# Storing pairwise products in twelve exact transfers in place of two of all partitions

### What does this kernel compute?

```python
e = jnp.stack([tbl_0[ids[:, 0]], ..., tbl_25[ids[:, 25]]], axis=1)        # (2048, 26, 128)
combined = jnp.concatenate([dense[:, None, :], e], axis=1)                # (2048, 27, 128)
interactions = jnp.einsum('bnd,bmd->bnm', combined, combined)
z = jnp.concatenate([dense, interactions[:, _TRIU_I, _TRIU_J]], axis=1)
h = jnp.concatenate([z, dense], axis=1)                                   # (2048, 607)
h = jnp.maximum(h @ W_top1 + b_top1, 0.0)                                 # 512
h = jnp.maximum(h @ W_top2 + b_top2, 0.0)                                 # 256
y = h @ W_top3                                                            # 1
```

### What was edited?

Each of the four runs is stored by three transfers: partitions 0 to 13 with columns 1 to 26, partitions 14 to 26 with columns 15 to 26, and partitions 14 to 26 with the 13 repeated columns. The waits on the stores count 12 transfers in place of 2.

```diff
+STORES = ((0, CIRCLE + 1, 1, NF, 1),
+          (CIRCLE + 1, NF, CIRCLE + 2, NF, CIRCLE + 2),
+          (CIRCLE + 1, NF, NF, WIDE, 0))
...
             into = into.rearrange("(p w) s -> p w s", w=WIDE)
-            eng.dma_start(into[:, 0:NF, :], products).then_inc(stored, 16)
-            eng.dma_start(into[:, NF:WIDE, :], products[:, 0:CIRCLE, :]).then_inc(stored, 16)
+            for run in range(RUNS):
+                for n0, n1, w0, w1_, m0 in STORES:
+                    rows_of = slice(run * TILE + n0, run * TILE + n1)
+                    eng.dma_start(into[rows_of, w0:w1_, :], products[rows_of, m0:m0 + w1_ - w0, :]).then_inc(stored, 16)
...
             def load(u):
-                sp.wait_ge(gram_stored, 32 * (u + 1))
+                sp.wait_ge(gram_stored, 16 * RUNS * len(STORES) * (u + 1))
```

More of the change, by code:

```diff
@@ L282, in _ @@
             store_products(sp, last_scratch[0], last_gram[0], first_half_stored)
-            sp.wait_ge(first_half_stored, 32)
+            sp.wait_ge(first_half_stored, 16 * RUNS * len(STORES))
             sp.wait_ge(sum_ready, sum_no["H", NU - 2, O1 - 1] + 1)
@@ L286, in _ @@
                 load_last(sp, 0, c, (0, 1), first_half_loaded[0])
-            sp.wait_ge(last_stored, 32)
+            sp.wait_ge(last_stored, 16 * RUNS * len(STORES))
             for c in range(ZCH):
@@ L315, in _ @@
                         ).then_inc(rows_loaded[j % 2][k], 16)
-            pool.wait_ge(first_half_stored, 32)
+            pool.wait_ge(first_half_stored, 16 * RUNS * len(STORES))
             pool.wait_ge(sum_ready, sum_no["H", NU - 2, O1 - 1] + 1)
@@ L321, in _ @@
                 load_last(pool, 0, c, (2, 3), first_half_loaded[1])
-            pool.wait_ge(last_stored, 32)
+            pool.wait_ge(last_stored, 16 * RUNS * len(STORES))
             for c in range(ZCH):
@@ L472, in take_products @@
             if u > 0 and a == 0:
-                eng.wait_ge(gram_stored, 32 * u)
+                eng.wait_ge(gram_stored, 16 * RUNS * len(STORES) * u)
             into = last_gram[a][:, :, b * GQ:(b + 1) * GQ]
```

### Where does the old version spend its time?

The page is one execution under the profiler, slowest core; times in us unless marked ns, Lnnn a source line. Parts: engine busy times, 40 slices in busy tenths (PEclk is TensorE's granted clock), DMA queues, the critical chain, the costliest instruction groups (busy, mean ns, idle before and its releaser), DMA issues.

```text
span 384.5 us, 13667 instructions
## 1 busy us (share of the span) xinstructions
PE 349.6 (91%) x6212; PEld 322.5 (84%) x6212; DVE 234.3 (61%) x220; ACT 178.8 (47%) x261; POOL 243.7 (63%) x259
## 2 busy tenths in 40 slices
PE   0766699999999999999999999999999999957897
PEld 0765599998999999998989999998999899945796
DVE  5879998874586864856376864866386755500010
ACT  2647326363536444553526444544536353532532
POOL 6888877777777777776765757575757757100330
PEclk9989999999999999999999999999999999996999
DMA  7999843255245344344244434344235422410230
GB/s 214 251 249 266 261 129 126 54 202 137 78 140 194 87 138 138 113 152 150 54 135 175 110 107 138 120 134 139 66 120 187 143 69 65 156 30 11 83 90 9
DMA packets 30098, 50.18 MB, mean 131 GB/s; under 512 B 18048, under 2 KB 20124, under 8 KB 30042
## 3 DMA queue, kind: packets, MB, share of 16 engines
q1 hardware_dynamic: 21074, 30.69, 25.0%
q0 software_dynamic: 8064, 15.93, 15.0%
q10 hardware_dynamic: 904, 2.70, 2.6%
HBM read 38.80 MB, written 10.49 MB: 128 GB/s over the span
## 4 chain that ended last, share of the span: by engine, by line
PE 80%; DMA 8%; DVE 5%; SPq 3%; issue 2%; ACT 1%; DVEq 0%
PE sums L347 21%; PE sums L349 19%; PE quads L366 12%; PE sums L386 11%; PE turned L335 7%; PE sums L397 6%; DMA hot_ids<-ids_by_unit 6%; PE sums L377 3%; DVE onehot L499 3%; SPq L247 2%; DVE hot_lo L486 2%; DMA gram_scratch<-gram 1%; DMA z<-gram_scratch 1%; PE sums L412 1%; PE sums L459 1%
## 5 line engine op out<-in xcount | busy, mean ns | idle before, releaser
L312 POOL DMA_INDIRECT rows<-table,all_ids x240 | 235.9, 983 | 91.2 <-issue 68.6
L499 DVE TENSOR_TENSOR onehot<-hot_ids,numbers 125x1024 fp32r<-125x1024 int32 x176 | 206.5, 1217 | 83.4 <-PE sums L349 59.2
L347 PE MATMUL sums<-onehot,hot_hi 125*128 125x256 f32 x704 | 181.6, 296 | 20.1 <-DVE hot_lo L486 19.0
L349 PE MATMUL sums<-onehot,hot_lo 125*128 125x256 f32 x704 | 173.0, 284 | 0.0
L347 PEld LDWEIGHTS sums<-onehot,hot_hi 125*128 125x128 f32 x704 | 134.6, 191 | 23.3 <-issue 12.2
L349 PEld LDWEIGHTS sums<-onehot,hot_lo 125*128 125x128 f32 x704 | 134.7, 191 | 0.0
L558 ACT ACTIVATE feats<-sums 128x256 f32<-128x256 f32 x88 | 60.7, 690 | 107.4 <-PE sums L349 103.5
L541 ACT ACTIVATE feats<-turned 128x512 f32<-128x512 f32 x64 | 74.0, 1167 | 10.6 <-PE turned L335 10.4
L366 PEld LDWEIGHTS quads<-feats 128*27 128x27 f32 x4096 | 44.6, 105 | 15.2 <-issue 3.6
L366 PE MATMUL quads<-feats 128*27 128x27 f32 x4096 | 53.7, 193 | 3.3 <-ACT feats L541 2.1
L386 PE MATMUL sums<-z,w 117*128 117x256 f32 (+1 forms) x192 | 45.7, 375 | 5.6 <-DMA z<-gram_scratch 5.6
(11 more groups left out here) (44 smaller groups left out, 82.6 us busy)
## 6 DMA issues: line engine op xcount, KB each, us to landing
hot_ids<-ids_by_unit SPq DMA_DIRECT2D x8, 768.0 KB
gram_scratch<-gram SPq DMA_DIRECT2D x7, 864.0 KB, 3.8
hot_ids<-ids_by_unit SPq DMA_DIRECT2D x8, 640.0 KB
rows<-table,all_ids POOLq DMA_INDIRECT x240
gram_scratch<-gram SPq DMA_DIRECT2D x7, 416.0 KB, 4.5
feats<-table SPq DMA_DIRECT2D x6, 448.0 KB
z<-gram_scratch SPq DMA_DIRECT2D x84, 29.2 KB
feats<-table ACTq DMA_DIRECT2D x3, 448.0 KB
```

The lines of the kernel that those rows point to most:

```text
L312: nc.gpsimd.indirect_dma_start(out=rows[:, j % 2, f, :], out_offset=None, in_=tables[t], in_offset=bass.IndirectOffsetOnAxis(ap=all_ids[:, ...
L347: nc.tensor.matmul(sums[:, n % SB, 0:UNIT], hot_hi[0:TP, t, chunk, :], pick, start=(chunk == 0), stop=False)
L349: last = nc.tensor.matmul(sums[:, n % SB, 0:UNIT], hot_lo[0:TP, t, chunk, :], pick, start=False, stop=(chunk == NCH - 1))
L499: nc.vector.tensor_tensor(onehot[0:TP, (2 * m + c2) % OB, :, :], hot_ids[0:TP, t, :].unsqueeze(1).to_broadcast([TP, HC, UNIT]), numbers[0: ...
```

### What were the times without the change?

| | |
|---|---|
| median of three runs | 386.06 us (385.98 to 387.49) |
| the profiled execution's own time | 386.31 us |
| span of its profile | 384.5 us |
| TensorE matmuls busy | 349.6 us, 91% of the span |
| VectorE, ScalarE, GpSimd busy | 234.3, 178.8, 243.7 us |
| TensorE idle before the matmuls of L386, ended by the load of z | 5.6 us, one wait, up to 348.40 |
| first matmul of L386 (reads z of the first unit) | at 95.4 us |
| a unit's store | transfers of 864 and 416 KB |

### What was expected?

TensorE was taken to bound the kernel, perhaps waiting around stores for the loads of z. The terms 2.4 + 2 + 3, less 1.5 for slack, made about 6 us more: 392.0 us, range 388.0 to 396.0.

### What happened to the run time?

Slower: a run takes 2.4% more time than it did.

The changed kernel took 396.04 us (median of 4 runs, 394.86 to 396.08) against 386.42 us for the kernel before on the same chip (385.98 to 387.49). The ratio is 1.0237, with a 95% interval of 1.0208 to 1.0267: slower by 9.6 us.

The account below looks back on a forecast made before the run.

Parts of the forecast that it names:

- The cost of an issue: Stores of products: twelve issues on one queue take about 5.2 us in place of 0.8, a store some 7.2 us.
- the way to a faster kernel by issues of 0.15 us: Stores: 14-partition issues cost 0.15 us, store lands after 3.6, seventh unit's wait shrinks 1.2, giving 384.9 us; chance of faster 0.08.
- Which stores are on the path: Loads of z behind the stores: seventh unit loses 2.4 us, first unit about 2, units between have slack.
- The tail: Last store, issued by ScalarE: 5.2 us of issues delay activations, TensorE stalls, last loads start nearly 4 us later; about 3 stay.
- 1.5 us taken off for slack: Whole kernel: 1.5 us subtracted from the sum 2.4 + 2 + 3 for slack the predictor could not see.

### Why the direction was right and the size too small

**The main cause.** The change cut a store's bytes nearly in half, from 1,280 to 689 KB, but made twelve issues of two, and issues on one queue run one after another: at about 0.41 us each here, though one moves only 39 to 91 KB (0.40 to 0.68 us in the other stores that were run). A store lasted 6.93 us from its first issue to the first load that waits for it, 4.96 of them issue; before it lasted 4.91 us, of which 0.80 were issue. The number of transfers alone shows it: with the old bytes cut into twelve transfers over all 128 partitions the store took 7.94 us and the kernel 400.88 us, with eight 6.85 us and 394.58 us, with two 4.91 us and 386.53 us. The bytes saved gave back about 1 us of each store, not the 3 that the extra issues cost. The loss has two places: with the seven unit stores alone in twelve transfers the kernel lost 6.7 us, with the last unit's alone 2.8.

**The cost of an issue (right).** It was read from a load of 13 partitions, 426 ns at the median, and put at 5.2 us for twelve, with a store of 7.2 us. Measured: 4.96 and 6.93 us. An issue of 13 or 14 partitions took 368 ns on SyncE and 391 ns on ScalarE, so the way to a faster kernel by issues of 0.15 us did not exist. (The 3.6 us that it gave for the store do not follow from its own terms either: 12 x 0.15 + 2 = 3.8.) The Trainium skill, "DMA: Bandwidth & Descriptors", section "Issuing engines are not separate DMA queues", calls the sequencer's time to start a DMA usually small relative to the DMA itself. For one transfer the trace agrees, 0.37 us of issue against about 2 us to land; for the twelve in a row the issues are 4.96 of 6.93 us, and the measurement decides.

**Which stores are on the path (right).** 2.4 us for the seventh unit and about 2 for the first were predicted. TensorE's wait in the seventh grew from 5.63 to 8.35 us, by 2.72, and in the first a wait of 2.40 us appeared. The units between show no wait of TensorE for z. In the seventh unit the first six matmuls behind the wait run at the lower clock in both kernels, in 2.92 us before and 2.93 us after, so the longer wait shows no cost beyond its length. With only the seven unit stores in twelve transfers the kernel took 392.57 us, 6.7 more than before.

**The tail (size right, way partly wrong).** About 3 us were predicted: ScalarE busy with issues, TensorE stalled by the activations behind them, and the last loads nearly 4 us late. With only the last unit's stores in twelve transfers the kernel took 388.67 us, 2.8 more. The stall by ScalarE was there, but 1.17 us only; 1.50 us before it came from the first half's loads, a wait that was not foreseen: GpSimd's part of these loads had been released by TensorE's sums, and now it was released by the first half's store, which took 6.24 us from its first issue at 362.94 to the first load at 369.18. The last loads cost nothing of their own: they started 8.65 us later than before, but TensorE was by then 8.4 us late, and it did not wait for them.

**The step that failed: 1.5 us taken off for slack.** The terms made 2.4 + 2 + 3 = 7.4 us, and 1.5 were taken off "for slack I can't see". No such slack showed. Parts alone add up to 6.7 + 2.8 = 9.5 us, and the measured loss is 9.6. So the forecast of 392.0 us fell 4 us short, and 396.04 us lies at the upper end of the range of 388.0 to 396.0 (0.04 us above it), whose width was not worked out from the terms. Besides the deduction, the sum had no term for what built up between the second and the seventh store, where the start of the store slipped from 1.69 to 3.10 us behind the kernel before, 1.4 us in all.

**What stays open.** Those 1.4 us could not be put down to a named wait. VectorE's waits for the looked-up ids, which are loaded by the same queue behind the stores and loads of z, grew from 22.8 to 38.0 us in all, but TensorE shows no wait for VectorE that would carry it on. What did grow is TensorE's idle time before the matmuls of the products for which the profile shows no releaser: 0.4 us in all before, 1.5 us after. With only the unit stores in twelve transfers it was 1.7 us, and the slip between the same two stores 1.8 us. With twelve transfers of 32 partitions it was 0.4 us, and there was no slip (3.02 us late at the second store, 3.06 at the seventh); nor was there one with twelve transfers at the end alone. So the slip goes with this idle time, and twelve transfers a unit do not bring it each time; what the idle time is stays open. Nor did any run split the twelve issues over two queues, so how much of the loss that would take back is not shown.

### What carries over to other kernels?

Before you cut a transfer to exactly what is needed, price the issues: with a reader that waits for the last of n transfers on one queue, n issues of 0.4 to 0.7 us each and 2 us or more of landing (0.41 and 1.97 us in the changed kernel) stand against the one landing of the large transfer, here 4.1 us for 1,280 KB. Where an engine that computes issues them as well, its queue is shut for as long: ScalarE's was for 5.04 us here. And if a sum from rows is complete, don't shave it by slack that no row shows.

### What did the runs show of the hardware that was not expected?

Nearly half the bytes less was not nearly half the work. The DMA view of the fourth unit's store (queue: packets, MB, share of 16 engines), first the kernel before, from 204.52 to 209.45, then the changed one, from 206.09 to 213.02:

```profile
q1 hardware_dynamic: 288, 1.31, 69.5%
```

```profile
q1 hardware_dynamic: 320, 0.71, 43.8%
```

That is 69.5% of 16 engines for 4.93 us and 43.8% for 6.93 us: 55 and 49 us of engine time, 11% less for 46% fewer bytes.

How many partitions a transfer has decides how many DMA engines carry it. Stores of 27 and 13 partitions, eight a unit, landed 3.59 us after the last issue, though twelve of 32 partitions with half as many bytes again (1,280 against 871 KB) needed 2.24. The trace counts 248 packets in such a store: 160 of data and 22 for each of the four pairs of transfers, which are 9 + 13 if each engine that takes part adds one. The Trainium skill, "DMA: Bandwidth & Descriptors", section "Why a DMA increments its semaphore by 16 and not by 1", states that a transfer runs on the largest number of engines up to 16 that divides the slowest dimension of both its sides; the packets agree, 27 partitions on 9 engines and 13 on 13. That the nine engines alone made the landing long is not shown: eight transfers of 32 partitions, on 16 engines each, landed in 2.69 us, but their issues took 5.40 us in place of 4.44, and the store was as long (7.97 and 8.03 us).

Eight transfers were slower when each kept to a block of 32 partitions than when each went over all 128: 7.97 against 6.85 us a store for the same bytes. The issues themselves stretched, 5.40 against 3.82 us. By the DMA view of the fourth store their packets filled 62.7% of 16 engines for 7.97 us, against 58.3% for 6.46 us: 80 and 60 us of engine time for the same 1.31 MB. With twelve transfers this difference was not to be seen (8.00 and 7.94 us).

New waits of TensorE cost clock in some kernels and not in others. With twelve transfers of 16 partitions it waited 1.83 us for the first unit's loads, until 96.25, and from 97.75 to 101.16 its granted clock was 0.50, the lower of its two levels (1.2 GHz, not 2.4). The matmuls, 0.80 us later than in the kernel before when the wait ended, were 2.26 us later by 100.75. The same showed around the end of the first unit's wait with twelve and with eight transfers of 32 partitions, and of a wait at the tail with twelve of 16 and of 128; the changed kernel, after a wait of 2.40 us in the first unit, kept 1.00. So kernel times that lie 1.5 to 3 us apart here need not tell of the stores; the durations of the stores do.
